# The QKV products of two slices placed one unit later in the first attention of a four-layer block

## The chip, the cores and the metric

One core of a Trainium2 chip runs the whole program. The metric is the device time of one execution in microseconds. TensorE (PE), VectorE (DVE), ScalarE (ACT), GpSimd (POOL) and SyncE (SP, which issues the DMAs) each run their own instructions in their own order and meet at semaphores.

## The reference

The input x is 16 sequences of 128 tokens with 128 channels; ctx is a context of the same shape. Four layers follow each other, each added to x after a normalization of the tokens:

```
x = x + L0_xattn(layernorm(x), ctx)      # 16 heads of 8, q from x, k and v from ctx, softmax, Wo
x = x + L0_ffn(layernorm(x))             # 128 -> 384 -> 128, silu(gate) * up
x = x + L1_xattn(layernorm(x), ctx)      # 16 heads, head norm and rotation of q and k, biases
x = x + L1_ffn(layernorm(x))             # router over 16 experts, causal attention, output experts
```

The change touches the first of them alone: q = x Wq^T, k and v from ctx, scores = q k^T / sqrt(8), softmax over the keys, times v, and the output projection.

## The kernel before, in words

The 16 sequences ("slices") are worked on in 4 groups of 4. All is in SBUF; a group of one attention layer has 16 units (`UNITS`), four per slice, and one unit is four heads. The loop over units is `core` (L394). Each engine runs it with its own steps, and the order in which they are called is the order of its instructions. In unit n TensorE does, in this order: the scores of unit n+6 (L729), the shifted and transposed scores of unit n (L741 four times, L743), in every second unit the products of the probabilities with V for two units (L758), then the side steps of this unit, and last one of the steps of the previous slice's output: `step_o` (L767, four transposes) in unit 2 of four, `step_on` (L772) in unit 3, `step_out` (L776) in the next. ScalarE does the exponential of unit n (L1029), copies the output OS (L1036) or OT (L1040), and then its side steps. VectorE does the transposes of the maxima (L1337) in every fourth unit, the maximum of unit n+6 (L1328), its output steps and its side steps.

Side steps are the preparation of the next group, beside the units of the present one. Tables written by hand say in which unit each stands: `WHEN[layer]` (L433), with `FIRST[layer]` (L439) in its place for group 0. An entry with four numbers has one for each slice of the group; a number of 16 or more is a unit of the group itself. `side_steps` (L444) puts them in the order of the table, and all slices of one entry together, so that in one unit two slices' `project` come ahead of their `lo`. For layer 0 the steps are:

- `stats`, `var`, `xh`: the normalization on VectorE (L1186 to L1209), with GpSimd's power (L574).
- `xt` (unit 2): TensorE transposes the four slices (L671) into PSUM bank 6, ScalarE copies them to XT (L974).
- `project` of slice s: TensorE multiplies the tokens with Wq (L701) and the context with Wkv (L702), into bank 6 for slices 0 and 2 and bank 7 for 1 and 3. Slice 0 waits for XT, slices 2 and 3 for the bank to be read by both other engines (`wait_taken`). ScalarE writes the high parts of q and k (L967, twice) and copies V (L984).
- `lo` of slice s: VectorE writes the low parts (L1220, twice), from the same bank, when V is copied.
- `turn` (slice 0 in unit 6): TensorE transposes Q and K (L714, eight times) once `lo` of the slice is done and the banks are free, which for slice 0 means all four slices.
- `move1`, `move2`, `move3`: ScalarE copies K (L1003, L1004, L1012, L1013, L1017), VectorE copies Q (L1238). Those of slice 3 of the group before stand in units 1 and 2 of the next group.

GpSimd moves V (L586) when the group before no longer needs it. SP spreads Q into QD by four DMAs a slice (L353) and loads the context of the next group (L322) when the last product of the present one is done. Groups 1, 2 and 3 are prepared beside the units of groups 0, 1 and 2. The text calls a preparation by the group that it prepares.

Of the kernel before, what the change touches and what calls it, by code (L numbers as in the profile page):

```python
# [60 lines left out]
def build(nc, a, out):  # L61
    ctx = ExitStack()
    with ctx:
        def sb(name, shape, dt=F32):
            return ctx.enter_context(nc.sbuf_tensor(name, shape, dt))
# [41 lines left out]
        stats = sb("stats", [128, GROUP, 6])  # L107
        mean, dmean, sqdev, var = (sb(n, [128, GROUP]) for n in ("mean", "dmean", "sqdev", "var"))
# [285 lines left out]
        def core(g, step_scores, step_mt, step_pv, step_o, step_on, step_out, step_add, side, side_first=False):  # L394
# [11 lines left out]
            for n in range(UNITS if has_next else UNITS + TILES + LAG):  # L406
# [19 lines left out]
                if of(through) and side_first:  # L426
# [3 lines left out]

        WHEN = ({"stats": 0, "var": 0, "xh": 1, "xt": 2, "project": (2, 3, 4, 5), "lo": (2, 3, 4, 5),  # L433
                 "turn": (6, 10, 14, 17), "move1": (6, 10, 14, 17), "move2": (7, 11, 15, 18), "move3": (8, 12, 16, 18)},
                {"stats": 0, "var": 0, "xh": 1, "xt": 2, "project": (2, 3, 3, 4), "sum": (3, 3, 4, 4), "newton": 5,
                 "scale_k": 5, "scale_q": 5, "rope1": 5, "rope2": 5, "hi": (5, 8, 10, 12), "lo": (5, 9, 11, 13), "rest1": 6,
# [1 line left out]

        FIRST = (dict(WHEN[0], project=(2, 3, 4, 7), lo=(2, 3, 4, 7), turn=(6, 13, 16, 17), move1=(6, 13, 16, 17),  # L439
                      move2=(6, 13, 16, 18), move3=(6, 13, 16, 18)),  # L440
                 dict(WHEN[1], lo=(5, 8, 15, 15), turn=(6, 13, 16, 17), move_q=(6, 13, 16, 17), move1=(6, 13, 16, 17),
                      move2=(6, 13, 16, 18), move3=(6, 13, 16, 18), hi=(5, 8, 15, 15)))

        def side_steps(layer, g, prepare):  # L444

            side = {}
            for group, shift in ((g, -UNITS), (g + 1, 0)):
                if isinstance(group, int) and not 0 <= group < GROUPS:
                    continue
                steps = prepare(group)  # L450
                table = FIRST[layer] if isinstance(group, int) and group == 0 else WHEN[layer]
                for name, when in table.items():
# [1237 lines left out]
```

How the kernel before makes its waits and increments, by code:

```python
        @block.sync  # L309
# [26 lines left out]
            def next_ctx(L, g):  # L336
                if g < GROUPS:
                    sp.wait_ge(L.proj_ps, GROUP * g)
                    load_ctx(L, g)
                elif L is L0 and g == GROUPS:
                    sp.wait_ge(L0.proj_ps, B)
                    load_ctx(L1, 0)
# [1 line left out]
            def spread_q(L, n):  # L344
                sp.wait_ge(L.q_sb, n + 1)
                if n >= 2:
                    sp.wait_ge(L.st_ps, TILES * (n - 1))
                elif L is L1:
                    sp.wait_ge(L0.st_ps, TILES * B)
                for j in range(4):
                    r = slice(32 * j, 32 * j + 32)
                    sp.dma_start(QD[r, n % 2, :, j, :].bitcast(F32), QT[r, n % GROUP].bitcast(F32)).then_inc(L.qd_in[n % 2], 16)
            sp.wait_ge(zeros, 4)
            for L in (L0, L1):
                next_ctx(L, 1)
                for n in range(B):
                    if n % GROUP == GROUP - 1:
                        next_ctx(L, n // GROUP + 2)
                    spread_q(L, n)
            with sp.Fori(0, GROUPS) as g:
                sp.wait_ge(M.x_done, g + 1)
                sp.dma_start(out[:, bass.ds(g * GROUP, GROUP), :], X[:, bass.ds(g * GROUP, GROUP), :]).then_inc(stored, 16)
            sp.wait_ge(stored, 16 * GROUPS)
# [20 lines left out]
        def wait(engine, semaphore, value):  # L386
            if not isinstance(value, int) or value > 0:
                engine.wait_ge(semaphore, value)
```

## Time and profile before

| | |
|---|---|
| median of 3 runs | 577.03 us |
| range of the runs | 575.67 to 577.34 us |
| profiled execution, its own time | 577.13 us |
| its span, first to last instruction | 575.1 us |
| mean granted TensorE clock | 0.893 of full |
| TensorE matmul busy | 449.1 us (78%) |
| VectorE busy | 406.9 us (71%) |
| ScalarE busy | 330.1 us (57%) |
| GpSimd busy | 141.3 us (25%) |

The span is what the trace covers; the time has some 2 us around it. Busy time is not time on the path that sets the end: what an engine waits for is in the idle time noted behind an instruction. In the timeline, a line is one instruction or a row of like ones; "[2.06 <-ACT XT L974]" says that the engine was idle for 2.06 us before it and that ScalarE's instruction of L974 released it.

### The profile page before, as it was taken

How to read it: one execution, taken by the hardware profiler on the slowest of the kernel's cores; microseconds unless marked ns; L12 is line 12 of the kernel's file. 1: busy time of each engine (PE TensorE's matmuls, PEld its weight loads, DVE VectorE, ACT ScalarE, POOL GpSimd, SP SyncE). 2: the span in 40 equal slices, each digit the busy share in tenths (PEclk: the TensorE clock that was granted, in tenths of full speed). 3: DMA queues.
4: the chain of work that ended last, by engine and by line, in shares of the span. 5: the costliest groups of instructions: out<-in, count | busy, mean ns of one | idle time of the engine just before them, and what ended most of it. 6: DMA issues, size and time to landing. Idle time of an engine off the chain costs nothing.

```text
span 575.1 us, 10383 instructions
## 1 busy us (share of the span) xinstructions
PE 449.1 (78%) x3466; PEld 353.1 (61%) x3466; DVE 406.9 (71%) x1133; ACT 330.1 (57%) x745; POOL 141.3 (25%) x134
## 2 busy tenths in 40 slices
PE   3669889898579793766885886797787888999687
PEld 2446667565357572544664564565677777888676
DVE  3457857577858878658657857876587898884644
ACT  7567959689342143746854955975544726538230
POOL 3000100002421213122033032010363633624500
PEclk9679989899798896587987987999878999999898
DMA  7502112121000000010111110110000000000000
GB/s 204 197 2 56 38 38 48 27 50 42 14 6 2 0 19 19 19 38 18 39 34 23 33 23 15 27 38 15 1 1 0 1 2 19 1 14 7 1 18 19
DMA packets 24522, 16.80 MB, mean 29 GB/s; under 512 B 4128, under 2 KB 22176, under 8 KB 24352
## 3 DMA queue, kind: packets, MB, share of 16 engines
q1 hardware_dynamic: 24480, 16.26, 11.1%
q8 instruction: 23, 0.38, 0.3%
q14 instruction: 19, 0.16, 0.1%
HBM read 6.82 MB, written 1.05 MB: 14 GB/s over the span
## 4 chain that ended last, share of the span: by engine, by line
PE 43%; DVE 30%; ACT 15%; issue 10%; POOL 2%; ACTq 0%; DVEq 0%; POOLq 0%
PE bank L714 5%; PE bank L917 4%; PE bank L758 3%; PE bank L729 3%; PE bank L743 3%; ACT P L1029 3%; PE bank L741 3%; PE bank L767 2%; PE bank L702 2%; ACT KT L1017 2%; DVE negm L1328 2%; PE bank L861 2%; DVE XH L1209 2%; PE bank L862 2%; PE bank L863 2%
## 5 line engine op out<-in xcount | busy, mean ns | idle before, releaser
L1328 DVE TENSOR_REDUCE negm<-bank 128x4 bf16<-128x512 f32 x128 | 86.9, 686 | 14.7 <-PE bank L729 12.9
L1029 ACT ACTIVATE P<-bank 128x512 f32<-128x512 f32 x128 | 77.2, 604 | 25.0 <-PE bank L743 23.7
L729 PE MATMUL bank<-KD,QT 128*128 128x512 f32 x128 | 67.6, 540 | 14.6 <-DVE negm L1328 8.8
L714 PE MATMUL bank<-ident,QK 128*128 128x128 f32 x256 | 43.9, 328 | 37.0 <-DVE QK L1220 21.5
L743 PE MATMUL bank<-QD,KT 128*128 128x512 f32 x128 | 64.9, 507 | 0.0
L714 PEld LDWEIGHTS bank<-ident,QK 128*128 128x128 f32 x256 | 36.5, 171 | 45.8 <-DVE QK L1220 25.7
L741 PE MATMUL bank<-MT,sel 128*128 128x128 bf16 x512 | 54.4, 232 | 1.8 <-DVE MT L1337 1.8
L861 PE MATMUL bank<-wqkv_hi,QK 128*128 128x384 f32 x128 | 49.3, 385 | 3.0 <-DVE wide L1505 2.6
L574 POOL TENSOR_TENSOR rstd<-vpe,mhalf 128x4 f32<-128x4 f32 x16 | 16.2, 1013 | 136.2 <-DVE vpe L1203 136.2
L741 PEld LDWEIGHTS bank<-MT,sel 128*128 128x128 bf16 x512 | 32.1, 104 | 23.7 <-issue 17.8
L862 PE MATMUL bank<-wqkv_lo,QK 128*128 128x384 f32 x128 | 46.3, 361 | 0.0
L863 PE MATMUL bank<-wqkv_hi,QK 128*128 128x384 f32 x128 | 46.2, 361 | 0.0
L758 PE MATMUL bank<-P,V 128*32 128x128 f32 x1024 | 44.1, 293 | 0.0
L729 PEld LDWEIGHTS bank<-KD,QT 128*128 128x128 f32 x128 | 28.4, 224 | 22.1 <-issue 12.2
L917 PE MATMUL bank<-wmo,TH 128*128 128x128 f32 x256 | 36.7, 294 | 4.9 <-DVE TH L1623 4.9
L917 PEld LDWEIGHTS bank<-wmo,TH 128*128 128x128 f32 x256 | 35.2, 207 | 7.5 <-issue 4.8
L1507 DVE SCALAR_TENSOR_TENSOR wide<-bank,RW,wide 128x192 f32<-128x192 f32 x80 | 28.6, 410 | 14.6 <-PE bank L863 13.0
L1113 ACT ACTIVATE P<-bank,RW 128x192 f32<-128x192 f32 x64 | 22.3, 432 | 26.0 <-PE bank L863 23.4
L758 PEld LDWEIGHTS bank<-P,V 128*32 128x32 f32 x1024 | 25.6, 114 | 16.9 <-issue 15.7
L1344 DVE RECIPROCAL osum<-bank 128x16 f32<-128x16 f32 x32 | 8.2, 256 | 31.9 <-PE bank L767 31.6
L767 PE MATMUL bank<-ident,OS 128*128 128x128 f32 x128 | 23.5, 315 | 8.8 <-DVE X L1354 6.9
L1623 DVE TENSOR_TENSOR TH<-ATT,bank 128x512 f32<-128x512 f32 x32 | 21.6, 683 | 11.5 <-PE bank L917 5.9
(198 smaller groups left out, 1054.4 us busy)
## 6 DMA issues: line engine op xcount, KB each, us to landing
QD<-QT SPq DMA_DIRECT2D x128, 64.0 KB, 2.1
CT<-ctx_dram SPq DMA_DIRECT2D x8, 256.0 KB, 3.1
wide<-wqkv_dram SPq DMA_DIRECT2D x1, 1536.0 KB, 6.7
X<-x_dram SPq DMA_DIRECT2D x4, 256.0 KB, 5.2
out_dram<-X SPq DMA_DIRECT2D x4, 256.0 KB, 2.0
wmo<-wmo_dram SPq DMA_DIRECT2D x1, 512.0 KB, 6.9
wkv<-wkv_dram SPq DMA_DIRECT2D x2, 128.0 KB, 3.6
HT<-wg_dram SPq DMA_DIRECT2D x1, 192.0 KB, 5.3
```

Of the source, the lines that this page charges most:

```text
L714: i = nc.tensor.transpose(bank[SIDE[w]][:, t * S:(t + 1) * S], QK4[:, s, w, 4 * t:4 * t + 4].rearrange("p h a d -> p (h a d)"), ident[:])
L729: nc.tensor.matmul(bank[S_BANK[n % 2]][:], QT[:, s, t, :], KD[:, s % 2, t].rearrange("p j k -> p (j k)"), start=True, stop=True).then_inc( ...
L741: nc.tensor.matmul(dst[:, j * S:(j + 1) * S], sel[:, 4 * t + j, :], MT[:, s, :], start=(j == 0), stop=False, skip_group_check=True)
L743: nc.tensor.matmul(dst[:], KT[:, s, t, :], QD[:, s % 2, t].rearrange("p j q -> p (j q)"), start=False, stop=True, skip_group_check=True).t ...
L758: i = nc.tensor.matmul(bank[O_BANK][32 * j:32 * j + 32, t * S:(t + 1) * S], V[:, s, 4 * t + j, :], P[:, n % PRING, j * S:(j + 1) * S], sta ...
L767: i = nc.tensor.transpose(bank[M_BANK][:, t * S:(t + 1) * S], OS[:, s, t * S:(t + 1) * S], ident[:])
L861: nc.tensor.matmul(dst, hi, w_hi, start=True, stop=False)
L862: nc.tensor.matmul(dst, hi, w_lo, start=False, stop=False)
L863: nc.tensor.matmul(dst, lo, w_hi, start=False, stop=True).then_inc(M.y_ps, 1)
L917: i = nc.tensor.matmul(bank[OUT_BANK][:, s * C:(s + 1) * C], MX[:, c % 2, s * S:(s + 1) * S], wmo[:, c, :], start=(c == 0 and s == 0), sto ...
L1029: nc.scalar.activation(P[:, n % PRING, :], bank[ST_BANK[n % 2]][:], ACT.Exp, scale=SCORE_SCALE)\
L1328: V_.tensor_reduce(negm[:, s, 4 * t:4 * t + 4], bank[S_BANK[n % 2]][:].rearrange("p (j k) -> p j k", j=4), AX, ALU.max, negate=True).then_ ...
```

## The change

Two numbers in each of two entries of layer 0's table: `project` and `lo` go from units 2, 3, 4, 5 to units 3, 4, 4, 5 for slices 0 to 3. The table is read by TensorE, ScalarE and VectorE. `FIRST[0]`, the table of group 0, gives both entries itself and stays as it is.

```diff
-        WHEN = ({"stats": 0, "var": 0, "xh": 1, "xt": 2, "project": (2, 3, 4, 5), "lo": (2, 3, 4, 5),
+        WHEN = ({"stats": 0, "var": 0, "xh": 1, "xt": 2, "project": (3, 4, 4, 5), "lo": (3, 4, 4, 5),
                  "turn": (6, 10, 14, 17), "move1": (6, 10, 14, 17), "move2": (7, 11, 15, 18), "move3": (8, 12, 16, 18)},
```

## Rows read from the trace of the kernel before

**Rows 1.** The page: span, busy time by engine, the exponential.
```profile
span 575.1 us, 10383 instructions
...
PE 449.1 (78%) x3466; PEld 353.1 (61%) x3466; DVE 406.9 (71%) x1133; ACT 330.1 (57%) x745; POOL 141.3 (25%) x134
...
L1029 ACT ACTIVATE P<-bank 128x512 f32<-128x512 f32 x128 | 77.2, 604 | 25.0 <-PE bank L743 23.7
```

**Rows 2.** Waits, 0 to 200 us: who waited for whom, total us, times, longest.
```profile
PE bank L701 <- ACT XT L974: 7.5, 4, 2.3
```

**Rows 3.** Timeline, TensorE, group 2: start us, us, engine, line, operation, idle before.
```profile
69.58 1.11 PE L671 MATMUL bank<-ident,XH 128*128 128x128 f32 x4 [0.37 <-DVE XH L1209]
...
72.75 0.48 PE L701 MATMUL bank<-wq,XT 128*128 128x128 f32 x2 [2.06 <-ACT XT L974]
...
73.50 0.90 PE L767 MATMUL bank<-ident,OS 128*128 128x128 f32 x4
...
74.06 0.78 PE L729 MATMUL bank<-KD,QT 128*128 128x512 f32 x1
...
75.75 1.08 PE L758 MATMUL bank<-P,V 128*32 128x128 f32 x16
...
76.76 0.62 PE L701 MATMUL bank<-wq,XT 128*128 128x128 f32 x2
...
77.69 0.47 PE L729 MATMUL bank<-KD,QT 128*128 128x512 f32 x1
...
78.52 0.38 PE L701 MATMUL bank<-wq,XT 128*128 128x128 f32 x2
...
79.32 0.48 PE L729 MATMUL bank<-KD,QT 128*128 128x512 f32 x1
...
80.83 0.49 PE L701 MATMUL bank<-wq,XT 128*128 128x128 f32 x2
...
83.54 0.63 PE L714 MATMUL bank<-ident,QK 128*128 128x128 f32 x4 [1.02 <-DVE QK L1220]
```

**Rows 4.** Timeline, ScalarE and VectorE in the same stretch.
```profile
72.03 0.59 ACT L974 COPY XT<-bank 128x512 f32<-128x512 f32 x1
...
77.97 0.27 ACT L1040 COPY OT<-bank 128x128 f32<-128x128 f32 x1 [1.51 <-PE bank L772]
...
78.98 0.75 DVE L1220 TENSOR_TENSOR QK<-bank,QK 128x256 fp32r<-128x256 f32 x2 [2.70 <-ACT VR L984]
...
82.64 0.76 DVE L1220 TENSOR_TENSOR QK<-bank,QK 128x256 fp32r<-128x256 f32 x2 [0.84 <-ACT VR L984]
```

**Rows 5.** Timeline, TensorE, group 1.
```profile
39.17 0.49 PE L701 MATMUL bank<-wq,XT 128*128 128x128 f32 x2 [2.25 <-ACT XT L974]
...
44.41 0.38 PE L701 MATMUL bank<-wq,XT 128*128 128x128 f32 x2
...
49.20 1.06 PE L714 MATMUL bank<-ident,QK 128*128 128x128 f32 x8 [1.02 <-DVE QK L1220]
```

**Rows 6.** Timeline, TensorE, group 3.
```profile
107.10 0.48 PE L701 MATMUL bank<-wq,XT 128*128 128x128 f32 x2 [2.06 <-ACT XT L974]
...
117.94 1.06 PE L714 MATMUL bank<-ident,QK 128*128 128x128 f32 x8 [1.02 <-DVE QK L1220]
```

**Rows 7.** Stretches ahead of group 1 and in group 2: length, busy us of each engine, clock, DMA.
```profile
35.00:36.00 1.00, 1.00 (x7) 0.80 (x6) 1.00 (x4) 0.97 (x2) 0.00 (x0) 0.50 0.00 0
69.58:83.54 13.96, 10.87 (x84) 7.55 (x84) 7.63 (x24) 9.15 (x24) 0.46 (x1) 0.88 0.12 29
71.00:72.00 1.00, 0.00 (x0) 0.00 (x0) 0.75 (x2) 0.98 (x2) 0.00 (x0) 1.00 0.00 0
72.00:73.00 1.00, 0.25 (x2) 0.26 (x3) 0.00 (x0) 0.62 (x2) 0.00 (x0) 1.00 0.00 0
74.00:75.00 1.00, 1.00 (x7) 0.69 (x7) 0.52 (x3) 0.52 (x3) 0.00 (x0) 0.50 0.00 0
77.00:78.00 1.00, 1.00 (x6) 0.75 (x7) 0.00 (x0) 0.03 (x1) 0.00 (x0) 0.96 0.47 101
```

## The prediction

> **What bounds the kernel now.** I read the page first: TensorE is the busiest engine at 78% and VectorE has 71% [rows 1], so no engine is full and the time is made of waits between engines. Then the list of waits of the first attention, to see which wait stands where the moved products stand: TensorE waited 7.5 us in four waits (one for each group, group 0 too) for ScalarE's copy of the transposed tokens (XT), the longest 2.3 us [rows 2]. Then the timeline around that wait, in each of the three groups whose products are placed by the changed table, and last the granted clock there, in stretches of 1 us.
>
> The timeline of the second group prepared (group 2) shows the wait [rows 3, 4]. TensorE runs the four transposes of unit 2 at 69.58 for 1.11 us, so it is free at 70.69. The next instruction in its program is the product of slice 0, which needs XT; ScalarE gets to that copy only at 72.03, since the exponential and three copies of K come first in its queue, and TensorE goes on at 72.75 after 2.06 us idle. Behind that product, in order, stand work that needs nothing from XT: the step_o transposes (73.50), the score products of unit 3 (74.06) and the PV products (75.75). They were all held up by it. From the first product to the first transposes of QK (the turn of slice 0) it takes 83.54 - 72.75 = 10.79 us, and there TensorE waits once more (1.02 us), because VectorE's split of slice 3 is late. Group 3 is the same: 107.10 to 117.94, 10.84 us [rows 6]. Group 1: 39.17 to 49.20, 10.03 us, with 2.25 us of wait ahead [rows 5].
>
> The clock makes it dearer [rows 7]: TensorE has the full clock at 71 to 72 while it waits, then is granted half (1.2 of 2.4 GHz) at 74 to 75 while it works, and is at 0.96 of full in the slice from 77. The same unit's work, from the score product to the next slice's product, takes 76.76 - 74.06 = 2.70 us at the low clock and 80.83 - 79.32 = 1.51 us at full clock [rows 3].
>
> **The change part by part.** Instructions, DMAs and their number stay. On TensorE, ScalarE and VectorE, slices 0 and 1 go one unit later, slices 2 and 3 stay; so slices 1 and 2 now stand together in unit 4. This holds for groups 1, 2 and 3 of the first attention. Group 0 has its own table, and layer 1 too.
>
> *Slice 0 behind unit 3 on TensorE.* After the transposes (free at 70.69) come step_o, the scores of unit 3 and its PV products. Their inputs are ready: the score bank was read a unit before, the exponentials of units 0 and 1 are done, OS was copied. At full clock they cost 1.51 us, and step_o at most the 74.06 - 73.50 = 0.56 us that it took here: 2.07 us, against 2.06 us of wait. So they fit into the wait, and the product of slice 0 starts at 72.75 as before: XT is bound by ScalarE's queue, which the edit doesn't touch up to there. The cover of the moved work is this wait; without it they would cost their 2.07 us as before.
>
> *Slice 1.* Slice 0 to the next unit's scores takes 77.69 - 76.76 = 0.93 us, a unit without PV 78.52 - 77.69 = 0.83 us [rows 3]. So slice 1 starts at 72.75 + 0.93 + 0.83 = 74.51 instead of 76.76.
>
> *Slice 2, the added wait.* It uses slice 0's bank and waits for VectorE's split of slice 0. The slice before it used to be a unit away; now it is one short unit and a product away. I take the round trip of slice 1 in unit 3 of before, which has the same neighbours (on ScalarE the OT copy at 77.97 stands ahead of the split [rows 4]): from the unit-4 scores at 77.69 to the end of VectorE's split, 78.98 + 0.75 = 79.73, is 2.04 us. After the change the unit-4 scores start at 72.75 + 0.93 = 73.68; 73.68 + 2.04 = 75.72, and 0.14 us to TensorE (82.64 + 0.76 = 83.40 to the turn at 83.54), so slice 2 starts at 75.86. Without the wait it would be 74.51 + 0.80 = 75.31, so the new wait is 0.55 us. Queued behind it on TensorE are step_out and the scores of unit 5; nobody is short of them, since VectorE still has two splits to do. Bounds: 0 if TensorE comes late, and 75.86 to 76.5 if an exponential (0.60 us [rows 1]) comes in between.
>
> *Slices 2 and 3 and the turn.* Slice 2 to the scores of unit 5 0.80, the unit with PV 1.51, slice 3 to the turn 83.54 - 80.83 = 2.71 us. Slice 3 waits for the split of slice 1; the round trip of slice 3 itself took 83.40 - 80.83 = 2.57 us, so that of slice 1 ends at 74.51 + 2.57 = 77.08, before slice 3 is up at 78.17. Turn: 75.86 + 0.80 + 1.51 + 2.71 = 80.88 instead of 83.54. **Group 2 gains 2.66 us**; product 0 to turn is 8.13 us.
>
> *Group 3* has the same neighbours: 10.84 - 8.13 = **2.71 us**.
>
> *Group 1* has no previous group, so no step_o. Slice 0 at 39.17, slice 2 at 3.11 us later (as above) = 42.28, and from slice 2 to the turn as before, 49.20 - 44.41 = 4.79 us: 47.07, **2.13 us**. The wait ahead of it (2.25 us) holds the moved unit too: 36.92 + 1.51 = 38.4, before XT; at the low clock 36.92 + 2.70 = 39.6, 0.45 us late.
>
> *VectorE, ScalarE, GpSimd, DMA.* VectorE's maximum of unit 9 comes ahead of split 0 instead of behind it, which it can only like. ScalarE's work in the stretch is unchanged. GpSimd moves V after PV of unit 3, which comes earlier. SP's loads of Q and the context wait on counts that come earlier; both are used several units later. All of these I cost at nothing.
>
> *After the turn* everything is relative to the turn, with the same work and waits, so I take the gain as kept to the end of the group and of the kernel. The sum is 2.13 + 2.66 + 2.71 = **7.5 us**. The profiled execution took 577.13 us with a span of 575.1, against a median of 577.03; 577.1 - 7.5 = **569.6 us**.
>
> **The clock, rule against row.** The sum takes the full clock in unit 3, because in group 2 the low stretch stands right behind the idle one [rows 7], and that one is filled. What that is worth: if the clock falls there all the same, the moved work takes 0.56 + 2.70 = 3.26 us, and slice 0 starts 1.20 us late. The Trainium skill ("TensorE: Matmul & The Clock Gate", Part 1) says that the activity monitor runs free of the kernel, so that where a change of clock lands varies from run to run. By that rule the low stretches need not go with the wait, and the time would be nearer to the rival A than to the sum; one execution can't show how the place varies.
>
> **The rivals.** A change within 0.3% (1.7 us) can't be told from none here.
>
> *A. The waits go, the low clock stays* (or falls a unit later). Each group then loses 1.20 us of the gain: 7.5 - 3.6 = 3.9 us, **573.2 us**. For it: ahead of group 1, at 35 to 36 us, TensorE works at half the clock too, before its wait for XT [rows 7]. Against it: TensorE would be busy through from 69.6 to 75, and in group 2 half the clock follows the slices with TensorE at 0.00 and 0.25 busy [rows 7]. Chance 0.17.
>
> *B. The wait moves on.* Slices 0 and 2 share a bank and are now nearer; ScalarE serves slices 1 and 2 in one unit, so that the exponential of unit 5 and the copy of OS come behind both. If those give back all of it at the turn or in unit 7, the time is **577 us**. For it: ScalarE is busy for 9.15 of the 13.96 us from the transposes to the turn, VectorE for 7.63 [rows 7], and the stretch would shrink to 11.3. Against it: in the schedule above ScalarE's and VectorE's work is ready before TensorE's next step needs it, slice 2's wait apart. Chance 0.06.
>
> *C. Slower.* The clock falls at the transposes and stays low to the turn, as TensorE now has a wait at slice 2 as well. By 2.70 / 1.51 = 1.79, slice 0 to slice 2 (0.93 + 0.83 + 0.80 = 2.56 us) is 4.58, slice 2 to slice 3 (2.31) is 4.13, the rest about 3.1, slice 0 starts at 73.95: turn at 85.8, 2.2 us later than before, three times: **583.7 us**. It decides from the point where the low clock reaches beyond unit 4. Against it: the clock is back by 77, with TensorE busy [rows 7]. Chance 0.05.
>
> That the change doesn't do what it says is excluded: group 0's table overrides the two entries, and the other three groups read them.
>
> **How the numbers follow.** The forecast has 0.72, with a range of its own from 567.6 (no new wait at slice 2, 1.6 us more in all, and 0.4 us in group 1, where the low clock may go too) to 571.6 (0.6 us lost per group to ScalarE's order). A has 0.17, B 0.06, C 0.05. The likeliest is 569.6. The range for 8 in 10 takes in the forecast's own and the most of A: 567.6 to 573.4, just over A's own time; B and C are left out. Faster by over 0.3%: 0.72 + 0.17 = 0.89; within: 0.06; slower: 0.05.
>
> **What would show it.** In the changed profile: TensorE's wait for XT (L701 released by ACT L974) falls from 2.1 to nearly nothing in groups 1 to 3; L767, L729, L741, L743 and L758 of unit 3 stand ahead of L701, with L729 at 0.48 us and not 0.78; slice 0 to the turn takes 8.1 us; a new wait of 0.5 us stands ahead of the third L701, released by VectorE's L1220; the turn's own wait stays at 1.0 us. It is wrong if L701 of slice 0 starts over 0.5 us later than 3.2 us behind the transposes, if the third L701 waits over 1.5 us, or if what is gained by the turn is gone by unit 8. The second attention and all after it should take as long as before; if they differ by over 1 us, the cause is one that I haven't named.

## The result and the profile after

| | before | changed |
|---|---|---|
| median, same chip | 577.13 us (4 runs) | 568.13 us (4 runs) |
| range | 575.67 to 577.34 | 566.28 to 570.16 |
| span of the profiled execution | 575.1 us | 564.2 us |
| mean granted clock in it | 0.893 | 0.905 |

The ratio is 0.985, with a 95% interval of 0.9812 to 0.9888: faster by 9.0 us where 7.5 were forecast. On a second chip the same kernel took 568.33 us against 574.46, ratio 0.9878 (0.9851 to 0.9904), 6 to 7 us. Ratios and intervals here leave out a kernel's slow runs, those over 1.5% above its fastest; medians and ranges take in all runs.

The page of the changed kernel: span and busy time are the lines that answer to [rows 1].

```profile
span 564.2 us, 10383 instructions
...
PE 441.5 (78%) x3466; PEld 347.5 (62%) x3466; DVE 407.0 (72%) x1133; ACT 329.4 (58%) x745; POOL 141.2 (25%) x134
```

The number of instructions is the same, VectorE's and ScalarE's busy time too. TensorE's is 7.6 us less for the same 3466 matrix instructions: more of them ran at full clock.

The waits of the changed kernel up to 118 us (total us, times, longest), against [rows 2]:

```profile
PE bank L701 <- ACT XT L974: 2.3, 4, 1.1
...
PE bank L701 <- DVE QK L1220: 1.5, 3, 0.5
```

The wait for XT fell from 7.5 us to 2.3, of which 1.1 is group 0's, which has its own table. A new wait stands ahead of the third product in each of the three groups, 0.38 us in group 1 and 0.54 and 0.55 us in groups 2 and 3.

The timeline of group 2, TensorE and VectorE, against [rows 3, 4]:

```profile
65.78 1.11 PE L671 MATMUL bank<-ident,XH 128*128 128x128 f32 x4 [0.37 <-DVE XH L1209]
...
66.75 0.63 PE L767 MATMUL bank<-ident,OS 128*128 128x128 f32 x4
...
67.14 0.47 PE L729 MATMUL bank<-KD,QT 128*128 128x512 f32 x1
...
68.06 0.65 PE L758 MATMUL bank<-P,V 128*32 128x128 f32 x16
...
68.95 0.48 PE L701 MATMUL bank<-wq,XT 128*128 128x128 f32 x2 [0.24 <-ACT XT L974]
...
70.58 0.38 PE L701 MATMUL bank<-wq,XT 128*128 128x128 f32 x2
...
71.03 0.76 DVE L1220 TENSOR_TENSOR QK<-bank,QK 128x256 fp32r<-128x256 f32 x2 [1.97 <-ACT VR L984]
...
71.93 0.46 PE L701 MATMUL bank<-wq,XT 128*128 128x128 f32 x2 [0.54 <-DVE QK L1220]
...
74.32 0.49 PE L701 MATMUL bank<-wq,XT 128*128 128x128 f32 x2
...
77.03 1.06 PE L714 MATMUL bank<-ident,QK 128*128 128x128 f32 x8 [1.03 <-DVE QK L1220]
```

The four transposes at 65.78 and the product of slice 0 at 68.95 are 3.17 us apart, as before (69.58 and 72.75). What changed is what stands between: step_o, the scores of unit 3 and its PV products, where TensorE was idle. From slice 0 to the turn it is 77.03 - 68.95 = 8.08 us, where it was 10.79.

Groups 1 and 3, TensorE, against [rows 5, 6]:

```profile
37.83 0.49 PE L701 MATMUL bank<-wq,XT 128*128 128x128 f32 x2 [0.67 <-ACT XT L974]
...
45.40 1.06 PE L714 MATMUL bank<-ident,QK 128*128 128x128 f32 x8 [1.03 <-DVE QK L1220]
```

```profile
100.60 0.48 PE L701 MATMUL bank<-wq,XT 128*128 128x128 f32 x2 [0.24 <-ACT XT L974]
...
108.67 1.06 PE L714 MATMUL bank<-ident,QK 128*128 128x128 f32 x8 [1.03 <-DVE QK L1220]
```

Slice 0 to the turn is 7.57 us in group 1 (it was 10.03) and 8.07 in group 3 (10.84). The three together are 2.46 + 2.71 + 2.77 = 7.94 us shorter.

Stretches of group 2, columns as in [rows 7]:

```profile
65.78:77.03 11.25, 9.44 (x84) 6.51 (x84) 7.63 (x24) 9.05 (x24) 0.45 (x1) 1.00 0.14 35
67.00:68.00 1.00, 1.00 (x10) 0.67 (x8) 0.95 (x4) 0.96 (x3) 0.00 (x0) 1.00 0.00 0
69.00:70.00 1.00, 1.00 (x6) 0.79 (x6) 0.06 (x1) 0.32 (x1) 0.00 (x0) 1.00 0.31 66
70.00:71.00 1.00, 1.00 (x9) 0.90 (x9) 0.00 (x0) 0.99 (x5) 0.00 (x0) 1.00 0.52 110
```

The stretch from the transposes to the turn is 11.25 us instead of 13.96, with the same 24 instructions on VectorE and 24 on ScalarE, and the clock is 1.00 from end to end where it was 0.88.

That leaves 10.9 - 7.94 = 3.0 us of the profiled difference. 1.34 us of them come before any changed instruction of group 1: slice 0 starts at 37.83 against 39.17, 3.17 us behind the four transposes in both, since in this execution the low clock of 35 to 36 us [rows 7] did not fall there. The others come at the very end. Line L1628 adds the last layer's output to x, four times; the first is the kernel before, the second the changed one (start of the first and of the last):

```profile
L1628 DVE TENSOR_TENSOR X<-bank,X x4: 691/692/692, 477.3 to 571.8; 128x512 f32<-128x512 f32 x4
```

```profile
L1628 DVE TENSOR_TENSOR X<-bank,X x4: 691/692/692, 468.0 to 560.9; 128x512 f32<-128x512 f32 x4
```

At the turn of group 3 the changed kernel is 117.94 - 108.67 = 9.27 us ahead, at the first of these lines 9.3, at the last 10.9. So what the three groups gained is still there three layers later, and 1.6 us more appear in the last 90 us, where no instruction is different. The clock shows where these 1.6 us come from. TensorE of the kernel before has a second low stretch in that part, from 561 to 566 us; the changed kernel has none from 540 us to its last such line, and the clock falls only behind it. In the profiles of three runs below that have this stretch ahead of the last line as well (slice 1 alone, the second attention alone, slice 2 and the turn later) the four lines also span 94.4 us; in the changed kernel once more it falls behind it and they span 93.2. The first fence is the kernel before, the second the changed one, columns as in [rows 7]:

```profile
562.00:563.00 1.00, 1.00 (x7) 1.00 (x7) 0.00 (x0) 0.00 (x0) 0.00 (x0) 0.50 0.00 0
```

```profile
540.00:560.90 20.90, 18.73 (x141) 16.52 (x140) 10.23 (x17) 3.96 (x14) 0.00 (x0) 1.00 0.04 13
560.90:564.10 3.20, 0.00 (x0) 0.00 (x0) 0.69 (x1) 0.00 (x0) 0.00 (x0) 0.80 0.22 82
```

### The profile page after: what moved, and what is told of

It reads as the page before. It is cut to its first block, busy times and chain, and to the rows that moved or that the text cites. A ratio compares the mean times of both kernels' runs of the same rounds, so it can differ in the third digit from the quotient of the medians.

```text
span 564.2 us, 10383 instructions
## 1 busy us (share of the span) xinstructions
PE 441.5 (78%) x3466; PEld 347.5 (62%) x3466; DVE 407.0 (72%) x1133; ACT 329.4 (58%) x745; POOL 141.2 (25%) x134
## 4 chain that ended last, share of the span: by engine, by line
PE 41%; DVE 30%; ACT 16%; issue 10%; POOL 2%; ACTq 0%; DVEq 0%; POOLq 0%
PE bank L714 5%; PE bank L917 4%; PE bank L729 3%; PE bank L758 3%; ACT P L1029 3%; PE bank L743 3%; PE bank L767 2%; PE bank L741 2%; DVE negm L1328 2%; ACT KT L1017 2%; PE bank L861 2%; PE bank L702 2%; DVE XH L1209 2%; ACT QK L967 2%; PE bank L863 2%
## 5 line engine op out<-in xcount | busy, mean ns | idle before, releaser
L729 PE MATMUL bank<-KD,QT 128*128 128x512 f32 x128 | 65.9, 527 | 14.8 <-DVE negm L1328 9.0
L758 PE MATMUL bank<-P,V 128*32 128x128 f32 x1024 | 42.8, 287 | 0.0
L729 PEld LDWEIGHTS bank<-KD,QT 128*128 128x128 f32 x128 | 28.0, 221 | 22.1 <-issue 12.2
L917 PE MATMUL bank<-wmo,TH 128*128 128x128 f32 x256 | 35.2, 286 | 4.9 <-DVE TH L1623 4.9
L917 PEld LDWEIGHTS bank<-wmo,TH 128*128 128x128 f32 x256 | 33.8, 200 | 7.4 <-issue 4.7
L861 PEld LDWEIGHTS bank<-wqkv_hi,QK 128*128 128x128 f32 x128 | 26.7, 209 | 4.4 <-DVE wide L1505 2.9
L1003 ACT CAST KD<-bank 32x512 fp32r<-32x512 f32 x32 | 18.4, 574 | 17.9 <-PE bank L714 16.7
```

Of the source, the lines that this page charges most:

```text
L729: nc.tensor.matmul(bank[S_BANK[n % 2]][:], QT[:, s, t, :], KD[:, s % 2, t].rearrange("p j k -> p (j k)"), start=True, stop=True).then_inc( ...
L758: i = nc.tensor.matmul(bank[O_BANK][32 * j:32 * j + 32, t * S:(t + 1) * S], V[:, s, 4 * t + j, :], P[:, n % PRING, j * S:(j + 1) * S], sta ...
L861: nc.tensor.matmul(dst, hi, w_hi, start=True, stop=False)
L917: i = nc.tensor.matmul(bank[OUT_BANK][:, s * C:(s + 1) * C], MX[:, c % 2, s * S:(s + 1) * S], wmo[:, c, :], start=(c == 0 and s == 0), sto ...
```

## The experiments

### The changed kernel once more

> The changed kernel once more, to size its difference. Theory (three waits for XT filled, 7.9 us of the profiled 10.9 us; the rest is low-clock stretches that fell elsewhere by chance): the three stretches from slice 0 to the turn are 7.6, 8.1 and 8.1 us again, the median is 7.5 to 9 us below before, and the time outside of the stretches varies by 1 to 3 us between executions in either sign. Rival (the change speeds up the later layers as well): 9 to 11 us below before in every execution.

Measured: 568.33 us (567.02 to 568.69) against 574.46 (17 runs, 573.4 to 578.26). Slice 0 to the turn is 46.79 - 39.22 = 7.57, 78.42 - 70.35 = 8.07 and 110.05 - 101.97 = 8.08 us:

```profile
39.22 0.49 PE L701 MATMUL bank<-wq,XT 128*128 128x128 f32 x2 [0.91 <-ACT XT L974]
...
110.05 1.06 PE L714 MATMUL bank<-ident,QK 128*128 128x128 f32 x8 [1.03 <-DVE QK L1220]
```

In this execution slice 0 of group 1 stands at 39.22, where it was before, and the turn of group 3 is 117.94 - 110.05 = 7.89 us ahead: the sum of the three stretches and nothing else. The start at 37.83 in the first profile was chance. The rival that the later layers become faster is out: here the medians were 6 us apart. That is also less than the 7.5 to 9 us that I had expected, and less than the stretches gave in the profile.

Part of the difference can be followed behind the turn. From the turn of group 3 to the product of slice 3 in the first group of the second attention TensorE runs the same 589 matrix instructions (one is missing in the second trace). The kernel before took 86.13 us for them, the changed kernel 86.16 and here 87.27, at a lower clock:

```profile
117.94:204.07 86.13, 67.80 (x589) 50.11 (x589) 66.95 (x200) 42.41 (x81) 20.79 (x18) 0.92 0.08 17
```

```profile
110.05:197.32 87.27, 70.33 (x588) 51.42 (x589) 67.04 (x200) 42.62 (x81) 20.77 (x18) 0.88 0.08 17
```

So the gain is kept or not by where the low clock falls in work that the edit leaves alone. At the last layer's first line this execution was 7.5 us ahead of the profile before (469.8 against 477.3), at its last 8.8 (563.0 against 571.8), and there too the second low stretch fell behind the last line.

### Slice 0 alone, slice 1 alone

```diff
-"project": (2, 3, 4, 5), "lo": (2, 3, 4, 5),
+"project": (3, 3, 4, 5), "lo": (3, 3, 4, 5),
```

> Slices 0 to 3 in units 3, 3, 4, 5: slice 0 alone goes one unit later, slice 1 stays. Theory: the wait for XT is filled as in the changed kernel, but slice 1's product stands ahead of step_on, so ScalarE's OT copy and with it the split of slice 0 come some 0.7 us later and slice 2 waits 1.1 us or more for its bank: slice 0 to the turn 8.8 us in groups 2 and 3, less in group 1 (no OT copy), 570 to 571.5 us. Rival 1 (only the wait for XT matters): the same as the changed kernel within 0.5 us. Rival 2 (both moves are needed): 575 us or more.

```diff
-"project": (2, 3, 4, 5), "lo": (2, 3, 4, 5),
+"project": (2, 4, 4, 5), "lo": (2, 4, 4, 5),
```

> Slices 0 to 3 in units 2, 4, 4, 5: slice 1 alone goes one unit later. Theory: slice 0 still holds TensorE for 2.1 us until XT comes, and slice 1 only changes places with a unit's scores, so slice 0 to the turn stays at 10.8 us and the low clock stays: 576 to 578 us. Rival (part of the gain comes from slice 1's new place): 572 to 575 us.

Group 2 of each, TensorE, slice 0 moved alone first:

```profile
68.96 0.48 PE L701 MATMUL bank<-wq,XT 128*128 128x128 f32 x2 [0.24 <-ACT XT L974]
...
69.71 0.38 PE L701 MATMUL bank<-wq,XT 128*128 128x128 f32 x2
...
72.60 0.46 PE L701 MATMUL bank<-wq,XT 128*128 128x128 f32 x2 [1.20 <-DVE QK L1220]
...
77.69 1.06 PE L714 MATMUL bank<-ident,QK 128*128 128x128 f32 x8 [1.03 <-DVE QK L1220]
```

```profile
72.68 0.48 PE L701 MATMUL bank<-wq,XT 128*128 128x128 f32 x2 [2.06 <-ACT XT L974]
...
77.75 0.38 PE L701 MATMUL bank<-wq,XT 128*128 128x128 f32 x2
...
83.42 1.07 PE L714 MATMUL bank<-ident,QK 128*128 128x128 f32 x8 [1.03 <-DVE QK L1220]
```

Slice 0 alone: the stretch is 8.73 us, 0.65 longer than in the changed kernel, because slice 2's wait for its bank is 1.20 us instead of 0.54, just as expected if the OT copy comes behind slice 1's copies. The time is 568.73 us, ratio 0.9889 (0.9865 to 0.9914). That is 2 us less than expected and can't be told from the changed kernel's 568.33; the stretches are 1.3 us longer in all, and the mean clock of its runs was 0.904 to 0.913 against 0.896 to 0.902, so the difference of the stretches is made up for elsewhere: in the profile it is made up in the last layer, whose L1628 takes 91.8 us from the first to the last (471.2 to 563.0) where the changed kernel took 93.2 on the same chip. By the time alone the rival, that only the wait for XT matters, came true; by the stretches the theory did. Slice 1 alone: 574.42 us against 574.46, ratio 0.9991 (0.9972 to 1.001), and a stretch of 10.74 us with the wait for XT of 2.06 in place. The time lies in the rival's 572 to 575 us, but so does that of the kernel before on this chip, and the three stretches are within 0.1 us of before in all. The gain comes from slice 0's move; slice 1's makes room for the OT copy, 1.3 us in the stretches that the time of the whole doesn't show.

### The wait filled, the order kept

```diff
+                        if s == 0 and layer == 0 and not own_bank:
+                            wait(pe, L.x_done, GROUP * g - 5)
+                            for _ in range(8):
+                                nc.tensor.matmul(bank[M_BANK][:], sel[:, 0, :], sel[:, 0:4, :].rearrange("p h k -> p (h k)"),
+                                                 start=True, stop=True)
                         if s == 0:
                             pe.wait_ge(L.xT_sb, g + 1)
```

> The kernel before, with eight extra matrix products of 512 columns (bf16, constants, into the bank of the output steps, results unused) ahead of the wait for XT in groups 1 to 3: TensorE is busy in the wait and the order of the work stays. Theory (the low clock behind the wait comes from the idle time and costs 1.2 us a group): the unit behind slice 0 runs at full clock, L729 0.48 us and not 0.78, slice 0 to the turn 9.5 us instead of 10.8, 573 to 574 us. Rival (the low clock falls there whatever TensorE does): 577 us, with the low stretch still in units 3. Rival (overfilled, the products come out of the wait late): above 577 us, with slice 0 later than 3.2 us behind the transposes.

Group 2, TensorE (L697 are the added products, the trace has seven of the eight; the other lines are five higher than in the kernel before: L706 is its L701, L734 its L729):

```profile
69.42 1.67 PE L697 MATMUL bank<-sel 128*128 128x512 bf16 x7
...
71.44 0.48 PE L706 MATMUL bank<-wq,XT 128*128 128x128 f32 x2 [0.34 <-ACT XT L979]
...
72.55 0.48 PE L734 MATMUL bank<-KD,QT 128*128 128x512 f32 x1
...
74.06 0.49 PE L706 MATMUL bank<-wq,XT 128*128 128x128 f32 x2
```

and the stretch from the transposes to the turn:

```profile
68.28:80.70 12.42, 11.00 (x91) 7.31 (x92) 7.63 (x24) 9.14 (x24) 0.46 (x1) 1.00 0.14 33
```

571.29 us against 574.46, ratio 0.993 (0.9906 to 0.9953): a kernel that does more work for nothing is 3 to 4 us faster. Slice 0 still starts 71.44 - 68.28 = 3.16 us behind the transposes, so XT comes as late as it did. But the clock is 1.00 throughout, the score product behind it takes 0.48 us where it took 0.78 [rows 3], and slice 0 to the turn is 9.26 us (80.70 - 71.44); in groups 1 and 3 it is 8.51 and 9.27. The three are 1.52 + 1.53 + 1.57 = 4.6 us shorter than before. So of the 7.9 us, 4.6 were the low clock behind the wait and 3.3 the order of the work. Where the wait was left as it was, in the kernel before and in the profiles of slice 1 alone and of the second attention alone (below), the clock fell behind it in all three groups; where it was filled, with either kind of work, in none. The Trainium skill ("TensorE: Matmul & The Clock Gate", the section on HAM oscillation) tells of a kernel whose products wait 3 to 5 us for data: the array is throttled again in each wait, and the work behind it starts at the low clock. The trace agrees that each wait is paid for, here with 1.5 us for one of 2.06 us, and differs in the place: the first product behind the wait still had the full clock (0.48 us, and 72 to 73 us in [rows 7]), and half the clock was granted at 74 to 75.

### Three other placements in the first attention

```diff
-"project": (3, 4, 4, 5), "lo": (3, 4, 4, 5),
+"project": (3, 4, 5, 5), "lo": (3, 4, 5, 5),
```

> The changed kernel with slice 2 in unit 5 as well: units 3, 4, 5, 5. It takes the new wait of 0.54 us at slice 2 away, since unit 5's work stands between. Theory (that wait is on the path, but the turn is bound by the last split, so half of it comes back there): slice 0 to the turn 7.5 to 7.7 us instead of 8.1, in all 1 to 1.6 us below the changed kernel. Rival (the wait only moves to the turn, as ScalarE and VectorE get slices 2 and 3 at once): 8.1 us, no difference from the changed kernel.

```diff
-"turn": (6, 10, 14, 17), "move1": (6, 10, 14, 17), "move2": (7, 11, 15, 18), "move3": (8, 12, 16, 18)
+"turn": (7, 10, 14, 17), "move1": (7, 10, 14, 17), "move2": (8, 11, 15, 18), "move3": (9, 12, 16, 18)
```

> The changed kernel with the turn of slice 0 (and its copies) in unit 7, 8 and 9 instead of 6, 7 and 8. Theory (TensorE's 1.03 us wait ahead of the turn is on the path and unit 7 covers it): no wait ahead of the first L714 of a group, some 1 us less per group, 2 to 3 us below the changed kernel. Rival (the copies of K, now with slice 0 and slice 1 closer together, hold up the scores of unit 16): no difference, with a new wait at L729 or at the turn of slice 1.

> Slices in units 3, 4, 5, 5 and the turn of slice 0 in unit 7, both of the edits above together. Theory: with the turn a unit later the later splits of slices 2 and 3 are covered, so both waits of TensorE go, and it is the fastest of the placements in the first attention, 3 to 4 us below the changed kernel. Rival (one makes the other's gain impossible): no better than the better of the two alone.

Slice 2 in unit 5: slice 0 to the turn is 7.02, 7.37 and 7.36 us (44.07 - 37.05, 75.00 - 67.63, 105.92 - 98.56), 2.0 us less in all than in the changed kernel and more than the 1 to 1.6 us expected, with no wait at slice 2 and 1.1 us at the turn. The new wait was on the path to the turn. The whole took 566.39 us against 576.01, ratio 0.9848 (0.9828 to 0.9868), which can't be told from the changed kernel's 0.985 and 0.9878. The 589 matrix instructions behind the turn of group 3 took 88.62 us at a clock of 0.87, 2.5 us longer than in the kernel before.

The turn in unit 7 went the rival's way and further, since the rival had forecast no difference: 571.54 us, ratio 0.992 (0.9898 to 0.9942), some 3 us above the changed kernel's times on the two other chips. Both edits together, expected to be the fastest: 570.59 us, 0.9899 (0.9879 to 0.9919), no better than slice 2 in unit 5 alone, as the rival had it. The wait ahead of the first turn is gone, but two others stand behind it (the kernel with the turn in unit 7 alone):

```profile
84.29 0.49 PE L729 MATMUL bank<-KD,QT 128*128 128x512 f32 x1 [1.06 <-ACT KD L1013]
...
85.79 0.41 PE L714 MATMUL bank<-ident,QK 128*128 128x128 f32 x2 [0.48 <-ACT KT L1017]
```

The scores of unit 16 wait for the copies of K, which now come a unit later. From slice 0 to the turn of slice 1 it is 85.79 - 70.63 = 15.16 us, where the changed kernel has 84.63 - 70.35 = 14.28, and 0.9 us longer in the other two groups as well. This wait of TensorE was slack that ScalarE's copies need.

### The same move in the second attention

```diff
-"project": (2, 3, 3, 4), "sum": (3, 3, 4, 4), "newton": 5,
+"project": (3, 3, 4, 4), "sum": (3, 3, 4, 4), "newton": 5,
```

> The changed kernel with the same kind of move in the second attention, whose slices go from units 2, 3, 3, 4 to 3, 3, 4, 4. There TensorE waits 2.3, 2.5 and 2.7 us for the copy of the tokens (ATT) and then over 5 us ahead of the turn, for a chain over VectorE, ScalarE and GpSimd that starts with the last product. Theory (the chain starts earlier by the work that goes into the wait, 2 to 3 us a group): 5 to 8 us below the changed kernel. Rival (the chain is bound by slice 0's part or by VectorE's queue): 0 to 2 us below, with the wait at the turn longer by what was gained at ATT.

> The kernel before with the move in the second attention alone (slices from units 2, 3, 3, 4 to 3, 3, 4, 4), the first attention as it was. Theory (the two layers' gains are separate, since nothing of the first layer's placement is late in the second): 12 to 14 us below before, and the profile of the first attention as before, slice 0 to the turn 10.0, 10.8 and 10.8 us. Rival (the gain of the second attention came in part from where the changed first one put its low-clock stretches): under 10 us.

Group 0 of this layer has its own table, but takes these two entries from the general one, so four groups move.

The changed kernel with this move took 556.16 us against 576.01, ratio 0.9641 (0.9623 to 0.966). The third group of the second attention, TensorE, changed kernel first:

```profile
283.07 0.79 PE L701 MATMUL bank<-wq,ATT 128*128 128x128 f32 x2 [2.54 <-ACT ATT L974]
...
298.19 1.97 PE L714 MATMUL bank<-ident,QK 128*128 128x128 f32 x8 [5.27 <-DVE QK L1220]
```

```profile
280.99 0.48 PE L701 MATMUL bank<-wq,ATT 128*128 128x128 f32 x2 [0.72 <-ACT ATT L974]
...
292.86 1.97 PE L714 MATMUL bank<-ident,QK 128*128 128x128 f32 x8 [5.26 <-DVE QK L1220]
```

Slice 0 to the turn is 11.87 us instead of 15.12, and in this group the 5.3 us ahead of the turn are as long as they were: the chain that they wait for starts with the products, and the products come earlier. From turn to turn a group takes 292.86 - 251.68 = 41.18 us instead of 298.19 - 252.24 = 45.95. The whole is 12 us below the changed kernel, where I had expected 5 to 8.

With the second attention's move alone the first attention is as before (10.04, 10.79 and 10.83 us), and the second has the 11.87 us again. But the median of its six runs was 565.39 us against 574.47, 9 us and not the 12 to 14 of the theory; the ratio, 0.981 (0.9768 to 0.9852), is that of the five runs without the longest, whose median is 563.72, and gives 11 us. The six runs lay between 561.0 and 570.3 us, at mean clocks from 0.915 down to 0.895, and the profile is of the longest. How much of the gain is this chance isn't settled.

### Both layers

```diff
-"project": (2, 3, 4, 5), "lo": (2, 3, 4, 5),
+"project": (3, 4, 5, 5), "lo": (3, 4, 5, 5),
-"project": (2, 3, 3, 4), "sum": (3, 3, 4, 4), "newton": 5,
+"project": (3, 3, 4, 4), "sum": (3, 3, 4, 4), "newton": 5,
```

> Both layers: units 3, 4, 5, 5 in the first attention and 3, 3, 4, 4 in the second, all else as before. Theory (gains add): 8 to 9 us from the first and 12 to 13 from the second, 20 to 22 us below before, ratio 0.962 to 0.965. Rival (the first attention's further 1.7 us are lost in the clock): the same as with 3, 4, 4, 5 in the first.

> 3, 4, 4, 5 in the first attention and 3, 3, 4, 4 in the second once more, beside 3, 4, 5, 5 and 3, 3, 4, 4 on the same chip. Theory (the stretches of the first attention are 0.6 us a group longer than with 3, 4, 5, 5; what the two versions differed by otherwise was where low-clock stretches fell in the second attention): 556 to 560 us, within 2 us of the other, with turn to turn in the second attention 41 to 43 us. Rival (the version with slice 2 in unit 4 suits the clock better by itself): 3 us or more below the other again.

> 3, 4, 5, 5 in the first attention and 3, 3, 4, 4 in the second on the same chip as the version with 3, 4, 4, 5. Theory: 555 to 559 us, 0 to 2 us below it. Rival: 3 us or more above it.

With 3, 4, 5, 5: 559.29 us against 574.47, ratio 0.9712 (0.968 to 0.9744), 15 to 17 us and not 20. The first attention's stretches are the 7.03, 7.36 and 7.37 us that they should be, slice 0 to the turn in the second is 11.88, but from turn to turn it takes 293.88 - 251.22 = 42.66 us, 1.5 more than with 3, 4, 4, 5. Side by side on one chip 3, 4, 4, 5 had 556.92 us (554.71 to 560.28, ratio 0.9693, 0.9656 to 0.973) and 3, 4, 5, 5 had 559.22 (550.76 to 559.86). The second one's ratio, 0.964 (0.9572 to 0.9708), rests on its two runs of 550.76 and 558.75 us alone; by the medians it is 0.972. Both beat before and the changed kernel. I had expected 3, 4, 5, 5 to be 0 to 2 us ahead; its median is 2.3 us behind, and with such a spread which of them is better is open.

The profiles show what 3, 4, 5, 5 gains and loses. It has 2.0 us less up to the turn of group 3. The 589 matrix instructions behind it, of which only the second attention's move changes a few places, took 88.62, 88.50 and 88.54 us in its three profiles (clock 0.87 or 0.88), and 86.16, 87.27, 87.20 and 86.23 us in the four with 3, 4, 4, 5 (0.88 or 0.92). From turn to turn in the second attention it was 42.66 and 42.68 us against 41.18 and 41.24, with a turn of slice 1 at the low clock in the first pair alone. This came out alike each time, so it may not be chance; whether the placement brings it about isn't shown.

## Why the prediction was right, and where it wasn't

- **Slice 0 at XT, the moved unit under the wait.** Right: 3.17 us behind the transposes, with 0.24 us of wait left in groups 2 and 3. The cover that I had put at 2.07 of 2.06 us had 0.24 us to spare, mostly since step_o takes 0.39 us at full clock (66.75 to 67.14) and not the 0.56 that I took from the low clock.
- **The new wait at slice 2.** Right in place, releaser and size: 0.55 forecast, 0.54 measured; that it's on the path was shown by slice 2 in unit 5.
- **Slice 0 to the turn.** Groups 2 and 3: 8.13 forecast, 8.08 and 8.07 measured. That it came so close is in part luck. From slice 0 to slice 2 it was 2.98 us and not 3.11, as the 0.93 us that I took for slice 0 to the next scores lay partly in the low clock (0.78 measured), and from slice 2 to the turn 5.10 and not 5.02. Group 1: I forecast 7.90 us and it took 7.57. There slice 0 to slice 2 was 2.71 and not 3.11 us. 0.27 of that is the round trip, which I had taken from a unit with an OT copy: from slice 0's product to the end of VectorE's split it is 2.57 us in group 1, which has none, and 2.84 in group 2. The other 0.13 is again the 0.93.
- **The low clock's price, mis-sized.** I gave it 1.20 us a group in rival A. With the wait filled and the order kept it measured 1.5. My 1.20 was the excess of one unit; step_o (0.56 us against 72.55 - 72.19 = 0.36 with the wait filled) and the next product ran at the low clock as well. Rival A would have been at 573.8 us (577.1 - 7.9 + 4.6), not 573.2. It did not happen in either profile of the changed kernel.
- **"All after it should take as long".** This step failed. In the first profile 1.3 us came before group 1 and 1.6 us in the last layer; in the second nothing before group 1, 1.1 us less behind the turn of group 3, and 1.3 us more in the last layer. The sum had no term for the low-clock stretches in work that the edit doesn't touch. The range of the kernel before, 573.4 to 578.3 us over 17 runs, shows how much they are worth. In the last layer the one that moved is that of 561 to 566 us; whether an edit decides such moves, or the execution does, the runs don't show.
- **Rivals B and C.** Neither the turn nor unit 7 gave anything back. C's low clock did not come either: from the transposes to the turn the mean clock was 0.99 or 1.00 in all three groups of both profiles, with TensorE's longest idle time in groups 2 and 3 at 1.03 us.
- **The total.** 7.5 forecast, 9.0 measured on the first chip and 6 to 7 on the second, with 7.9 in the parts that the sum was about. The upper end of the forecast's own range should have been 571.4 by its terms (three times 0.6 us above 569.6), not 571.6.

## What to carry to other kernels

Where engines run in their own order, look for the first instruction that waits for another engine's result, and put the work behind it that doesn't need this result ahead of it: the work is free up to the length of the wait, and the wait may then stop costing clock too. Check the next user of each buffer, as two steps that share a bank come closer together. Not each wait that is left is worth filling: the turn one unit later removed 1.0 us of TensorE's idle time and made a group 0.9 us longer. And a gain of a microsecond in one place can be lost in another by the clock: compare the stretch and the whole.

## What wasn't expected of the hardware

A wait of 2 us cost 1.5 us more behind it through the clock, and eight useless products ahead of each of three such waits bought it back (3 to 4 us of the whole). The Trainium skill ("TensorE: Matmul & The Clock Gate", Part 1) has the clock change at places that vary from run to run; the runs here agree, and more so than I had thought: the same kernel, with the second attention's move alone, took 561 to 570 us, at mean clocks of 0.915 down to 0.895. For differences of 1 to 2 us the durations of a stretch in the trace (8.08 and 8.07 us in one execution, 8.07 and 8.08 in the next) tell far more than the time of the whole.
